# A linear attention with routed experts: new unit order, values spread by group, an early start, and 23 small expert tiles

## The chip, the core and the metric

The kernel runs on one core of a Trainium2 chip. A core has five engines with a queue each: TensorE (PE) multiplies, VectorE (DVE) and ScalarE (ACT) work on elements, GpSimd (POOL) issues here the indirect transfers, and SyncE (SP) all other transfers. They wait for each other through semaphores only. SBUF and PSUM have 128 partitions; PSUM has eight banks of 512 fp32 columns. The metric is device time in microseconds of one execution. Before the change it was 562.37 us, median of 3 runs (561.12 to 566.45).

## The reference

8192 tokens (32 sequences of 256) of width 128. First a gated linear attention of 16 heads, with 4 key and 8 value columns each, then a mixture of 8 experts, of which each token takes two:

```
state = state * exp(log_sigmoid(x @ Wg1 @ Wg2) / 16) + k[:, None] * v[None, :]   # per head, along a sequence
o     = einsum(q, state), normalised per head, * silu(x @ Wg + bg), @ Wo
x     = layernorm(x + o)
w, e  = top_2(x @ gate_w.T); w = softmax(w)
y     = sum over the two e of w * (silu(x @ w1[e]) @ w2[e])
out   = layernorm(x + y)
```

## The kernel before

The program has three stages, with every engine's queue written out by hand.

**Units.** Tokens go in 16 units of 512. All tensors of a unit are 128 partitions by 512 tokens. The state of a head is 4 keys by 8 values; it lies in 128 partitions times 4 groups `g` of 512 columns, so that one scan instruction per group runs the recurrence. For this, values must stand once for each key: `spread_values` on SyncE writes the unit's values `vs` to memory and reads them back four times into `kv`, one transfer for each key, each covering all groups. Row numbers are (key, value parity, head). Per unit VectorE computes the decays' minimum (`log_sigmoid_d`, L897), four `keys_values` (L905), four `scan` (L913), four `product` (L923), and for the unit before it `head_gate` (L930), `apply_gate` (L936) and the top two experts; for the unit two before it the routing (`one_hots`, `masks`, `slots`). ScalarE copies the projections out of PSUM (`copy_v` L492, `copy_k` L486, `copy_q`), does the softplus in three steps, and takes two roots: `head_root` makes `hrs` (L530), which `head_gate` waits for. TensorE projects the unit ahead (`values`, `keys`, `queries`, `decays`, `gate_inputs`, all L680), where `values` and `keys` share one bank, so that `keys` waits for `copy_v`; then `variances`, `residual`, `project_o`, and `heads`. GpSimd's `scatter` writes the token rows to the regions of their experts, eight transfers a unit, once `slots` is known. At the start PE, ACT and DVE wait for one semaphore, `const_in`, which counts all four transfers of constants.

**Tiles.** An expert's rows go in tiles of `TS` = 256; 71 tiles are always computed, the last of them empty where the counts are smaller. A table, made partly from the counts of the first 13 units and finished while the first tiles run (`late_table`), gives each tile its first row and expert. In the body of tile s, TensorE turns the rows of tile s+1 (two transposes, L676), multiplies tile s by `w1` (`hidden`, 12 matmuls, L817) and tile s-1 by `w2` (`outputs`, 8 matmuls, 16 records, L832). `hidden` works in a rounded fp32 format with three products: both the rows and the weights are split into a rounded part and a rest. VectorE makes both splits for tile s+1 (`split_rows` L1074 and L1076, `copy_weights` L1063 and L1065), then `fields(s)` (weights and destinations of the rows, four instructions on two elements, L1181 to L1190). ScalarE does `weight_tanh(s)` (L640), `weigh(s-2)` (L632, one instruction for each 128 rows, behind the outputs), `silu(s)` (L620). GpSimd's `give_back` returns each block of 128 rows by its own indirect transfer. The buffers of rows are a ring of four, so `fields(s)` waits until tile s-4 has been returned.

**Groups.** When all is returned, SyncE loads the results in 16 groups, which are summed, normalised and stored.

Of the kernel before, what the change touches and what calls it, by code (L numbers as in the profile page):

```python
# [22 lines left out]
I32 = mybir.dt.int32  # L23
# [5 lines left out]
P = 128  # L29
D = 128  # L30
# [17 lines left out]
TILES = (2 * TOKENS - E) // TS + E  # L48
# [3 lines left out]
RB = 4  # L52
DUMP = E * REGION
# [10 lines left out]
class Step:  # L64


    def __init__(self, i, c, m=2):
        self.i, self.c, self.m = i, c, m

    def __add__(self, k):  # L70
        return Step(self.i, self.c + k, self.m)

    def __sub__(self, k):
        return Step(self.i, self.c - k, self.m)
# [29 lines left out]
def steps(eng, first, loop_from, loop_to, last, m, body):  # L104
# [5 lines left out]
    with eng.Fori(loop_from // m, loop_to // m) as i:  # L110
        for c in range(m):
            body(Step(i, c, m), None)
    for s in range(loop_to, last + 1):
        body(Step(s // m, s % m, m), s)

# [12 lines left out]
def build(nc, x, projections, setup, others, Wg2, w1, w2, out):  # L128
    with ExitStack() as ctx:  # L129
# [89 lines left out]
        cnts = sb("cnts", [P, E], I32)  # L219
        ntf = sb("ntf", [P, E])  # L220
# [4 lines left out]
        used = sb("used", [P, E])  # L225
        texp = sb("texp", [P, TILES])
# [29 lines left out]
        const_in = sem("const_in")  # L256
# [12 lines left out]
        v_out, v_in = sem("v_out"), [sem("v_in0"), sem("v_in1")]  # L269
# [18 lines left out]
        bx_ps, bx_sb, bw_sb = sem("bx_ps"), sem("bx_sb"), sem("bw_sb")  # L288
# [26 lines left out]
        def _(sp):  # L315
# [7 lines left out]
            for dst, src in CONSTS:  # L323
                sp.dma_start(dst, src).then_inc(const_in, 16)
            load_x(Step(0, 1, XB), 1)
            def spread_values(s, k):
# [4 lines left out]
                wait(sp, v_in[s.par], s.half * (DK * 16))  # L331
# [3 lines left out]
                for k in range(DK):  # L335
                    sp.dma_start(kv[k * 2 * H:(k + 1) * 2 * H, s.par], vrows[s.par]).then_inc(v_in[s.par], 16)
# [18 lines left out]
            def load_rows(s, k):  # L355
# [5 lines left out]
                sp.dma_start(xl[:, s.of(RB)], rows[bass.ds(at, TS), :].rearrange("(p t) d -> p t d", p=P)  # L361
# [18 lines left out]
            steps(sp, FULL, -(-FULL // RB) * RB, TILES, TILES - 1, RB, load_rows)  # L380


            for r, q in enumerate(returned):
                sp.wait_ge(q, len(range(r, TILES, RB)) * ST * 16)
# [23 lines left out]
        def _(pool):  # L408
# [27 lines left out]
            def give_back(s, k):  # L436
# [3 lines left out]
                s = s - 2  # L440
                pool.wait_ge(yo_sb, (s.n + 1) * ST)
# [858 lines left out]
```

## Time and profile before

| | us |
|---|---|
| median of 3 runs | 562.37 |
| the profiled execution | 563.09 |
| its span, first to last instruction | 561.2 |
| PE, DVE, ACT, POOL busy | 472.5, 427.5, 352.7, 308.3 |
| units, about | 7 to 250 |
| tiles, about | 251 to 509 |
| groups, about | 515 to 561 |

The busy time of an engine is the time in which at least one of its instructions runs. The profile also gives the idle time before an instruction and what ended it; on the engine that is full, this is time of the kernel. The granted TensorE clock was 0.956 of full speed on average.

### The profile page before, as it was taken

The numbers are of one execution on the slowest core, as the hardware profiler recorded it, in microseconds if no ns is written. First come the engines' busy times: TensorE is split into PE (matmuls) and PEld (weight loads), VectorE is DVE, ScalarE is ACT, GpSimd is POOL, SyncE is SP. The second block draws the span as 40 slices with busy tenths as digits, with TensorE's granted clock in tenths as the row PEclk, the third lists the DMA queues.
The fourth block names the chain that finished last, engine by engine and source line by source line (L and its number), as shares of the span: only waits on it lengthen the run. The fifth ranks groups of instructions, "written<-read, shape, count | busy, mean of one in ns | idle before, by whom it ended". The sixth has DMA issues, their size and how long they took to land. (4 is left out here: it accounts for less than half of the span.)

```text
span 561.2 us, 12836 instructions
## 1 busy us (share of the span) xinstructions
PE 472.5 (84%) x2919; PEld 355.4 (63%) x2920; DVE 427.5 (76%) x1319; ACT 352.7 (63%) x886; POOL 308.3 (55%) x296
## 2 busy tenths in 40 slices
PE   4588888888888888667979999999999999992892
PEld 2244434343333344337979999999999999992330
DVE  0589999999999999986667777777777777770595
ACT  1658888887888888834525555555555555552287
POOL 0000566666666666676766666666666665664021
PEclk9989999999999999976979999999999999997797
DMA  3844666666655554323422222222222222212895
GB/s 124 207 105 141 173 190 177 189 172 195 179 149 145 149 144 131 87 67 123 112 71 76 78 79 83 78 76 80 76 77 77 75 77 69 80 47 67 294 358 180
DMA packets 52909, 70.96 MB, mean 126 GB/s; under 512 B 8431, under 2 KB 31092, under 8 KB 52880
## 3 DMA queue, kind: packets, MB, share of 16 engines
q1 hardware_dynamic: 44240, 53.64, 33.6%
q0 software_dynamic: 8640, 17.00, 9.7%
q8 instruction: 10, 0.16, 0.1%
q14 instruction: 19, 0.16, 0.1%
HBM read 44.03 MB, written 27.49 MB: 127 GB/s over the span
## 5 line engine op out<-in xcount | busy, mean ns | idle before, releaser
L429 POOL DMA_INDIRECT expert_rows<-yres,slot x128 | 149.9, 1171 | 125.8 <-issue 95.1
L444 POOL DMA_INDIRECT expert_out<-yo,fdst x142 | 150.2, 1058 | 86.3 <-ACT yo L632 62.4
L832 PE MATMUL ps<-w2s,kv 128*128 x1136 | 140.9, 278 | 0.0
L832 PEld LDWEIGHTS ps<-w2s,kv 128*128 128x128 f32 x1136 | 135.4, 195 | 0.0
L817 PE MATMUL ps<-xb,state_r 128*128 128x256 f32 x852 | 119.3, 290 | 5.5 <-issue 3.3
L817 PEld LDWEIGHTS ps<-xb,state_r 128*128 128x128 f32 x852 | 107.0, 194 | 5.9 <-issue 5.9
L680 PE MATMUL ps<-xs,wx 128*128 128x512 f32 x160 | 82.6, 620 | 25.6 <-ACT vs L492 24.3
L632 ACT ACTIVATE yo<-ps,fw 128x128 f32<-128x128 f32 x142 | 44.5, 365 | 92.7 <-DVE fdst L1190 39.7
L620 ACT ACTIVATE kv<-ps 128x512 f32<-128x512 f32 x142 | 84.9, 598 | 22.3 <-PE ps L817 9.9
L913 DVE TENSOR_TENSOR_SCAN state<-dec,kv 128x512 f32<-128x512 f32 x64 | 75.9, 1209 | 0.0
L716 PE MATMUL ps<-state,others_c 128*128 128x512 f32 x128 | 67.0, 645 | 9.1 <-DVE state L923 8.8
L680 PEld LDWEIGHTS ps<-xs,wx 128*128 128x128 f32 x160 | 28.7, 195 | 63.5 <-ACT vs L492 37.3
L716 PEld LDWEIGHTS ps<-state,others_c 128*128 128x128 f32 x128 | 22.6, 197 | 50.5 <-DVE state L923 39.4
L1063 DVE CAST state_r<-w1s 128x512 fp32r x71 | 30.8, 434 | 29.9 <-issue 22.4
L1065 DVE TENSOR_TENSOR state_r<-w1s,state_r 128x512 fp32r<-128x512 f32 x71 | 49.3, 694 | 2.4
L905 DVE TENSOR_TENSOR kv<-kv,ks 128x512 f32<-128x512 f32 x64 | 42.2, 682 | 3.1 <-DMA kv<-values 3.1
L923 DVE TENSOR_TENSOR state<-qs,state 128x512 f32<-128x512 f32 x64 | 43.8, 687 | 0.2 <-issue 0.2
L1074 DVE CAST xb<-ps 128x256 fp32r<-128x256 f32 x71 | 30.1, 424 | 16.6 <-PE ps L676 15.4
L676 PE MATMUL ps<-setup_c,xl 128*128 128x128 f32 x142 | 27.5, 276 | 6.0 <-DMA xl<-expert_rows 5.2
L1076 DVE TENSOR_TENSOR xb<-ps,xb 128x256 fp32r<-128x256 f32 x71 | 30.1, 424 | 2.4
L740 PE MATMUL ps<-wo_wogw,go 128*128 128x136 f32 x128 | 20.2, 303 | 11.2 <-DVE go L936 11.2
L874 PE MATMUL ps<-state,setup_c 128*128 128x512 f32 x30 | 17.4, 666 | 12.0 <-DMA w1s<-expert_out 11.8
(124 smaller groups left out, 581.8 us busy)
## 6 DMA issues: line engine op xcount, KB each, us to landing
kv<-values SPq DMA_DIRECT2D x64, 256.0 KB, 4.6
xl<-expert_rows SPq DMA_DIRECT2D x71, 131.0 KB, 2.1
xs<-x SPq DMA_DIRECT2D x16, 256.0 KB, 4.5
values<-vs SPq DMA_DIRECT2D x16, 256.0 KB, 2.0
state<-expert_out SPq DMA_DIRECT2D x16, 256.0 KB, 4.6
w1s<-expert_out SPq DMA_DIRECT2D x16, 256.0 KB, 5.0
out<-yres SPq DMA_DIRECT2D x16, 256.0 KB, 3.1
expert_out<-yo,fdst POOLq DMA_INDIRECT x142, 2.3
```

The source lines that it names most:

```text
L429: pool.indirect_dma_start(out=rows, out_offset=bass.IndirectOffsetOnAxis(ap=slot[:, s % 2, m:m + 1], axis=0), in_=yres[:, s * TL + t, :], ...
L444: pool.indirect_dma_start(out=ybuf, out_offset=bass.IndirectOffsetOnAxis(ap=fdst[:, s.of(RB), t:t + 1], axis=0), in_=yo[:, s.of(RB), t, :] ...
L620: nc.scalar.activation(hb[:, s.par, 2 * b:2 * b + 2, :].rearrange("p f t -> p (f t)"), ps[:, 2 * s.par + b, :], ACT.Silu).then_inc(h_sb, 1)
L632: nc.scalar.activation(yo[:, s.of(RB), t, :], ps[:, 5 + s.par, t * D:(t + 1) * D], ACT.Copy, scale=fw[:, s.of(RB), t:t + 1]).then_inc(yo_s ...
L680: nc.tensor.matmul(bank, wx[:, w, :], xs[:, s.of(XB)], start=True, stop=True).then_inc(done, 1)
L716: mm = nc.tensor.matmul(obank, cen[:, g, :], state[:, s.par, g], start=(g == 0), stop=(g == G - 1))
L817: mm = nc.tensor.matmul(ps[:, 2 * s.par + f // 2, (f % 2) * TS:(f % 2 + 1) * TS], wb1[:, s.par, a, f * P:(f + 1) * P], xb[:, s.par, b, :], ...
L832: mm = nc.tensor.matmul(ps[:, 5 + s.par, t * P:(t + 1) * P], hb[:, s.par, f, t * P:(t + 1) * P], w2s[:, bass.ds(e, 1), f, :].rearrange("p ...
L905: v.tensor_tensor(kv[:, s.par, g], kv[:, s.par, g], ks[:, s.par], ALU.mult).then_inc(kv_sb, 1)
L913: v.tensor_tensor_scan(state[:, s.par, g], dec[:, s.par], kv[:, s.par, g], 0.0, ALU.mult, ALU.add).then_inc(scan_sb, 1)
L923: v.tensor_tensor(state[:, s.par, g], qs[:, s.par], state[:, s.par, g], ALU.mult).then_inc(qst_sb, 1)
L1065: v.tensor_tensor(wb1[:, s.par, 1, :], whole, wb1[:, s.par, 0, :].bitcast(F32), ALU.subtract).then_inc(bw_sb, 1)
```

## The change

Five edits:

- **Order of a unit.** DVE: all four `keys_values` stand before the first `scan`; the routing of the unit two before and `slots` move ahead; `product(1)` stands before `scan(3)`. ACT: `copy_v` and `head_root` ahead of `copy_k`, `row_fields` and `copy_q` moved. PE: `variances` and `queries` ahead of `keys`, `gate_inputs` between the heads.
- **Values by group.** Rows are numbered (value parity, head, key). Each of the four transfers now fills one group, in all 128 partitions, and has its own semaphore; the source row is read once for each key.
- **Start.** `const_in` becomes `proj_in`, `setup_in` and `others_in`. The projection weights are issued second, behind x. TensorE projects values first, waits for the setup, then keys, and so on.
- **Small tiles.** 56 whole tiles (`WHOLE`) are followed by 23 small ones (`HALVES`) of 128 rows. These have one transpose, four plain fp32 `hidden` matmuls on copies without a split, four `outputs` matmuls, one `weigh` and one returned block. The table gets a second late part; `late_table` is spread over tiles 1 to 15.
- **Split rows.** In whole tiles the rounded part of the rows is written by ScalarE (`lead_rows`, semaphore `bh_sb`), between `weigh` and `silu`. VectorE keeps the subtraction, and tile 0 whole.

```diff
+WHOLE = -(-(2 * TOKENS - E * (TS - 1)) // TS) // RB * RB
+HALVES = (2 * TOKENS - E) // P + E - ST * WHOLE
+TILES = WHOLE + HALVES
...
+def row_blocks(s, k):
+    return 1 if (s.late if k is None else k >= WHOLE) else ST
...
+            sp.dma_start(wx[:, WK:WV + 1, :], projections).then_inc(proj_in, 16)
+            sp.dma_start(setup_c[:], setup).then_inc(setup_in, 16)
+            sp.dma_start(wg2[:], Wg2).then_inc(setup_in, 16)
+            sp.dma_start(others_c[:], others).then_inc(others_in, 16)
...
-                for k in range(DK):
-                    sp.dma_start(kv[k * 2 * H:(k + 1) * 2 * H, s.par], vrows[s.par]).then_inc(v_in[s.par], 16)
+                for g in range(G):
+                    sp.dma_start(kv[:, s.par, g, :], vrows[s.par, :, g].unsqueeze(1).to_broadcast([2 * H, DK, UNIT])
+                                 ).then_inc(v_in[s.par][g], 16)
...
+            def lead_rows(s, k):
+                if not has(k, 1, TILES - 1) or row_blocks(s, k) == 1:
+                    return
+                act.wait_ge(bx_ps, s.n + 1)
+                wait(act, h_ps, (s.n - 1) * 2)
+                nc.scalar.activation(xb[:, s.par, 0, :], turned_bank(s, k)[:, 0:TS], ACT.Copy).then_inc(bh_sb, 1)
             def bodyb(s, k):
                 weight_tanh(s, k)
                 weigh(s - 2, None if k is None else k - 2)
+                lead_rows(s + 1, None if k is None else k + 1)
                 silu(s, k)
...
-            for stage in (values, decays, keys, queries, gate_inputs):
...
+            values(Step(0, 0, XB), 0)
+            pe.wait_ge(setup_in, 32)
             nc.tensor.transpose(tbank[0:16, 0:P], wg1, idn).then_inc(wg1t_ps, 1)
+            keys(Step(0, 0, XB), 0)
...
+                    if row_blocks(s, k) == 1:
+                        mm = nc.tensor.matmul(ps[:, 2 * s.par + f // 2, (f % 2) * TS:(f % 2) * TS + P],
+                                              wb1_f[:, s.par, 0, f * P:(f + 1) * P], xh[:, s.par],
+                                              start=True, stop=True)
...
+                if row_blocks(s, k) == 1:
+                    v.tensor_copy(xh[:, s.par], bank[:, 0:P]).then_inc(bx_sb, 1)
+                    return
+                if k == 0:
+                    v.tensor_copy(xb[:, s.par, 0, :], bank).then_inc(bh_sb, 1)
+                dve.wait_ge(bh_sb, s.n + 1)
```

How this moves instructions is seen in three places. First VectorE, the middle of the last unit ahead of the unit loop; before (`gate` is the head gate, `hrs` what it waits for, `go` the gated output):

```order
65 L913 SCALAR_TENSOR_TENSOR state<-dec,kv 128x512
66 L981 TENSOR_TENSOR mask<-oneh 128x32
67 L913 SCALAR_TENSOR_TENSOR state<-dec,kv 128x512 x2
68 L930 TENSOR_TENSOR gate<-gate,hrs 128x512
69 L905 TENSOR_TENSOR kv<-kv,ks 128x512
70 L936 TENSOR_TENSOR go<-ps,gate 128x512
71 L923 TENSOR_TENSOR state<-qs,state 128x512
72 L913 SCALAR_TENSOR_TENSOR state<-dec,kv 128x512
```

and now:

```order
60 L959 TENSOR_TENSOR kv<-kv,ks 128x512
61 L1035 TENSOR_TENSOR mask<-oneh 128x32
62 L967 SCALAR_TENSOR_TENSOR state<-dec,kv 128x512 x3
63 L984 TENSOR_TENSOR gate<-gate,hrs 128x512
64 L1044 TENSOR_REDUCE mask<-mask 128x8
65 L1052 TENSOR_TENSOR sprod<-oneh,ps 128x64
66 L990 TENSOR_TENSOR go<-ps,gate 128x512
67 L977 TENSOR_TENSOR state<-qs,state 128x512 x2
68 L967 SCALAR_TENSOR_TENSOR state<-dec,kv 128x512
```

The fourth `kv` product has moved from behind the head gate to ahead of the scans, and the routing has come forward. Second, ScalarE, the same unit, around the head root (`hln`, `hrs`), before:

```order
58 L492 ACTIVATE vs<-ps 128x512
59 L486 ACTIVATE ks<-ps 128x512
60 L528 ACTIVATE hln<-ps,eps 128x512
61 L530 ACTIVATE hrs<-hln 128x512
62 L508 ACT_TABLE_LOAD
```

and now:

```order
58 L561 ACTIVATE hln<-ps,eps 128x512
59 L563 ACTIVATE hrs<-hln 128x512
60 L519 ACTIVATE ks<-ps 128x512
61 L541 ACT_TABLE_LOAD
62 L544 ACTIVATE gate<-ps,setup_c 128x512
```

The keys' copy stands behind the root. Third, ScalarE in the fourth tile (`yo` is `weigh`, `kv` holds what `silu` writes), before:

```order
329 L640 ACTIVATE fth<-xl 128x2 [waits fchain,rows_in3]
330 L632 ACTIVATE yo<-ps,fw 128x128 [waits field_read,fchain,yo_ps]
331 L632 ACTIVATE yo<-ps,fw 128x128
332 L620 ACTIVATE kv<-ps 128x512 [waits yo_ps,h_ps]
333 L620 ACTIVATE kv<-ps 128x512 [waits h_ps]
```

and now:

```order
332 L677 ACTIVATE fth<-xl 128x2 [waits fchain,rows_in3]
333 L668 ACTIVATE yo<-ps,fw 128x128 [waits field_read,fchain,yo_ps]
334 L668 ACTIVATE yo<-ps,fw 128x128
335 L686 ACTIVATE xb<-ps 128x256 [waits h_ps,bx_ps]
336 L655 ACTIVATE kv<-ps 128x512 [waits yo_ps,h_ps]
337 L655 ACTIVATE kv<-ps 128x512 [waits h_ps]
```

The rounded part of the next tile's rows, `xb`, stands behind `weigh`.

## Rows read from the trace of the kernel before

**Rows 1.** Windows, the middle of the tiles: length, each engine's busy time, clock, DMA.

```profile
308.00:400.00 92.00, 92.00 (x818) 92.00 (x817) 68.06 (x218) 52.37 (x137) 58.51 (x55) 1.00 0.27 78
```

**Rows 2.** Timeline of VectorE in one unit: start, duration, operation, idle before.

```profile
130.55 0.69 DVE L897 SCALAR_TENSOR_TENSOR soft<-ps,soft 128x512 f32<-128x512 f32 x1
131.15 0.68 DVE L905 TENSOR_TENSOR kv<-kv,ks 128x512 f32<-128x512 f32 x1
...
134.24 2.37 DVE L913 TENSOR_TENSOR_SCAN state<-dec,kv 128x512 f32<-128x512 f32 x2
137.54 0.69 DVE L930 TENSOR_TENSOR gate<-gate,hrs 128x512 f32<-128x512 f32 x1 [0.93 <-ACT hrs L530]
```

**Rows 3.** One line's waits, L930 on VectorE: released by, us, times.

```profile
  ACT hrs L530: 13.3, 14
```

**Rows 4.** Timeline of ScalarE in the same unit.

```profile
135.38 0.60 ACT L486 ACTIVATE ks<-ps 128x512 f32<-128x512 f32 x1 [1.29 <-PE ps L680]
...
136.88 0.63 ACT L530 ACTIVATE hrs<-hln 128x512 f32<-128x512 f32 x1
```

**Rows 5.** The start: timelines, and one transfer with KB and us to landing.

```profile
1.17 0.42 SPq L324 DMA_DIRECT2D setup_c<-setup  x1
...
wx<-projections SPq DMA_DIRECT2D x1, 256.0 KB, 3.8
...
9.28 6.85 PE L680 MATMUL ps<-xs,wx 128*128 128x512 f32 x10
...
11.48 0.60 ACT L492 ACTIVATE vs<-ps 128x512 f32<-128x512 f32 x1 [9.48 <-PE ps L680]
...
20.89 1.90 DVE L905 TENSOR_TENSOR kv<-kv,ks 128x512 f32<-128x512 f32 x3 [3.08 <-DMA kv<-values]
...
30.18 0.69 DVE L897 SCALAR_TENSOR_TENSOR soft<-ps,soft 128x512 f32<-128x512 f32 x1
```

**Rows 6.** Timelines of TensorE and VectorE in the first tiles.

```profile
270.98 0.44 PE L676 MATMUL ps<-setup_c,xl 128*128 128x128 f32 x2 [0.90 <-DMA xl<-expert_rows]
...
281.23 0.17 DVE L1189 TENSOR_SCALAR fw<-fwd 128x2 f32<-128x2 f32 x1 [3.23 <-DMA expert_out<-yo,fdst]
...
284.83 2.90 PE L817 MATMUL ps<-xb,state_r 128*128 128x256 f32 x12 [3.26 <-issue]
```

**Rows 7.** Timelines of TensorE, ScalarE and VectorE around one tile in the loop.

```profile
395.67 0.38 PE L676 MATMUL ps<-setup_c,xl 128*128 128x128 f32 x2
395.81 1.63 PE L817 MATMUL ps<-xb,state_r 128*128 128x256 f32 x12
397.28 1.95 PE L832 MATMUL ps<-w2s,kv 128*128 x16
399.06 0.38 PE L676 MATMUL ps<-setup_c,xl 128*128 128x128 f32 x2
...
396.09 0.63 ACT L632 ACTIVATE yo<-ps,fw 128x128 f32<-128x128 f32 x2 [1.30 <-DVE fdst L1190]
396.80 1.28 ACT L620 ACTIVATE kv<-ps 128x512 f32<-128x512 f32 x2
...
396.55 0.42 DVE L1076 TENSOR_TENSOR xb<-ps,xb 128x256 fp32r<-128x256 f32 x1
397.39 0.43 DVE L1063 CAST state_r<-w1s 128x512 fp32r x1 [0.42 <-issue]
397.86 0.69 DVE L1065 TENSOR_TENSOR state_r<-w1s,state_r 128x512 fp32r<-128x512 f32 x1
...
399.17 0.15 DVE L1190 SCALAR_TENSOR_TENSOR fdst<-fsel,xl 128x2 int32<-128x2 f32 x1
```

**Rows 8.** Timelines at the drain of the tiles: TensorE, GpSimd, SyncE's queue.

```profile
505.46 3.74 PE L832 MATMUL ps<-w2s,kv 128*128 x32
...
512.79 0.98 POOL L444 DMA_INDIRECT expert_out<-yo,fdst  x1 [0.30 <-issue]
...
515.04 0.33 SPq L391 DMA_DIRECT2D state<-expert_out  x1
```

More of the change, by code:

```diff
@@ L101, in wait, with steps @@
     eng.wait_ge(sem, value)
-def steps(eng, first, loop_from, loop_to, last, m, body):
+def steps(eng, first, loop_from, loop_to, last, m, body, late=False):
     loop_to -= (loop_to - loop_from) % m
@@ L111, in steps, with upto, upto_ring @@
         for c in range(m):
-            body(Step(i, c, m), None)
+            body(Step(i, c, m, late), None)
     for s in range(loop_to, last + 1):
         body(Step(s // m, s % m, m), s)
+def row_blocks(s, k):
+    return 1 if (s.late if k is None else k >= WHOLE) else ST
+def upto(s, k, more=0):
+    if k is not None:
+        return ST * (k + more) - max(k + more - WHOLE, 0)
+    return s.n + more + WHOLE if s.late else (s.n + more) * ST
+def upto_ring(s, k):
+    if k is not None:
+        return sum(1 if t >= WHOLE else ST for t in range(k % RB, k, RB))
+    return s.turns(RB) + WHOLE // RB if s.late else s.turns(RB) * ST
 def has(s, k, count):
@@ L330, in spread_values @@
                 sp.wait_ge(v_sb, s.n + 1)
-                wait(sp, v_in[s.par], s.half * (DK * 16))
+                wait(sp, kv_sb, (s.n - 1) * G)
                 sp.dma_start(values_at[s.par], vs[:]).then_inc(v_out, 16)
@@ L379, in _ @@
             sp.wait_ge(table_sb, 4)
-            steps(sp, FULL, -(-FULL // RB) * RB, TILES, TILES - 1, RB, load_rows)
+            steps(sp, FULL, -(-FULL // RB) * RB, WHOLE, WHOLE - 1, RB, load_rows)
+            sp.wait_ge(table_sb, 6)
+            steps(sp, WHOLE, WHOLE, TILES, TILES - 1, RB, load_rows, True)
             for r, q in enumerate(returned):
-                sp.wait_ge(q, len(range(r, TILES, RB)) * ST * 16)
+                sp.wait_ge(q, sum(1 if t >= WHOLE else ST for t in range(r, TILES, RB)) * 16)
             yv = ybuf.rearrange("(c p t) d -> c p (t d)", c=2, p=P)
@@ L439, in give_back @@
                     return
-                s = s - 2
-                pool.wait_ge(yo_sb, (s.n + 1) * ST)
+                s, k = s - 2, None if k is None else k - 2
+                pool.wait_ge(yo_sb, upto(s, k, 1))
                 settle(pool)
-                for t in range(ST):
+                for t in range(row_blocks(s, k)):
                     pool.indirect_dma_start(
@@ L447, in give_back @@
                         oob_is_err=False).then_inc(returned[s.of(RB)], 16)
-            steps(pool, *SB, give_back)
+            tiles(pool, 0, RB, give_back)
             for s in range(GROUPS):
@@ L629, in weigh @@
                 act.wait_ge(field_read, s.n + 1)
-                wait(act, returned[s.of(RB)], s.turns(RB) * (ST * 16))
-                for t in range(ST):
+                wait(act, returned[s.of(RB)], upto_ring(s, k) * 16)
+                for t in range(row_blocks(s, k)):
                     nc.scalar.activation(yo[:, s.of(RB), t, :], ps[:, 5 + s.par, t * D:(t + 1) * D], ACT.Copy,
@@ L828, in outputs @@
                 pe.wait_ge(h_sb, (s.n + 1) * 2)
-                wait(pe, yo_sb, (s.n - 1) * ST)
-                for t in range(ST):
+                wait(pe, yo_sb, upto(s, k, -1))
+                for t in range(row_blocks(s, k)):
                     for f in range(FT):
@@ L1049, in body @@
                     v.tensor_copy(cnti[:], early_bank).then_inc(early_sb, 1)
+                apply_gate(s - 1, k1)
+                product(s, k, 0)
+                product(s, k, 1)
+                scan(s, k, 3)
+                top_two(s - 1, k1, 0)
+                slots(s - 2, k2)
+                product(s, k, 2)
+                top_two(s - 1, k1, 2)
                 product(s, k, 3)
-                slots(s - 2, k2)
                 logit_diff(s - 1, k1)
@@ L1199, in bodyb @@
                 late_table(k)
-            steps(dve, 0, 8, TILES - 1, TILES + 1, RB, bodyb)
+            tiles(dve, 0, 4 * RB, bodyb)
             def final_add(s):
```

224 lines of the change are left out of this document (132 added, 92 removed).

## Prediction

> **What bounds the kernel.** The profile was read by windows first, then by the timeline of each engine in one unit, then in one tile. In the middle of the tile loop TensorE is busy for 92.00 of 92 us [rows 1]: tiles are bound there by its work. In the unit loop it is VectorE that runs back to back, with a single hole: a unit starts with the minimum for the decays at 130.55, follows with 512-column products whose starts lie 0.60 apart, and stands idle 0.93 us before the head gate [rows 2]. Who waited for whom adds these holes up: 13.3 us in 14 units, all released by ScalarE's `hrs` [rows 3]. ScalarE is late there because it first stands 1.29 us for the keys' projection [rows 4]. The start, the change from units to tiles, and the drain are each bound by one chain of waits, read below.
>
> **Start.** Before, nothing begins until all four constants have landed. Values are projected at 9.28 and copied at 11.48, 2.2 us later; VectorE then waits 3.08 us for the spread values, so unit 0's decays stand at 20.89 - 3.08 - 0.69 = 17.12, and unit 1's at 30.18 [rows 5]. Now x and the projection weights suffice. The weights are the second issue, where the setup went at 1.17, and took 3.8 us to land: 5.0. The values' copy then starts at about 7.3, keys follow, and the decays' weights after them; ScalarE's three softplus steps end near 14. VectorE still has constants to prepare, so decays begin at 15.1 to 15.4. The spread is issued some 4 us earlier and lands by about 16, so the 3.08 us wait goes. Unit 0's 16 wide instructions take 9.9 us from there: 1 + 4 + 4 of 0.60, four scans at 1.13 to 1.21 apart. Unit 1 begins at 25.3, **4.9 us earlier**. Bounds: 3 (landing as late as 7) and 7 (nothing else in between).
>
> **Unit order.** The new row order leaves durations alone; only the wait changes. Laid out from the decays' start: four products, one-hots and masks put the first scan at 3.3, three scans end the hole's place at 6.7. ScalarE now takes the values' copy and the head root ahead of the keys' copy: without the 1.29 us wait and the 0.5 us copy, `hrs` ends at 136.88 + 0.63 - 1.8 = 135.7, 5.2 us into the unit, 1.5 us before it is wanted. Late next are TensorE's last heads: its output projection can begin at 8.2 and five more wide matmuls end it 0.1 to 0.2 us before VectorE's last product is there, so nothing waits. The values' transfers are issued some 0.7 us earlier in the unit and are covered by 2.7 us of slack. The holes go, and the 0.09 us by which back-to-back rows overlap (130.55 + 0.69 against 131.15 [rows 2]) comes to 14 x 0.09 = 1.2 us. In unit 1 TensorE's heads come behind an idle stretch and run slow, and I leave 0.9 us of wait there. **13.3 + 1.2 - 0.9 = 13.6 us less**, 7 to 15.
>
> **From units to tiles.** POOL scatters the rows of the last units back to back, and only then returns tile 0; tile 4's field on VectorE waits 3.23 us for that, TensorE 3.26, and after so long a gap its clock is low: the 12 hidden matmuls take 2.90 us instead of 1.63 [rows 6, 7]. A gap of 0.90 us just before had left them at full speed [rows 6]. In the new order slots stand two products (2 x 0.60) and a top-two (some 0.7) earlier in the unit, about 1.9 us, and POOL with them. VectorE's wait shrinks to about 1.3, TensorE's below 1, so the slow matmuls (1.3 us, and as much for the outputs) go as well. **5.0 less**; bounds 1.9 (clock still falls) and 6.
>
> **Whole tiles.** 56 of them stay, and their TensorE work is the same: from turn to turn 399.06 - 395.67 = 3.39 us [rows 7]. What moves is the first rounding of the rows from VectorE to ScalarE, behind `weigh`, which waits for the outputs of two tiles back. From the turn at 395.67, ScalarE begins `weigh` at 0.42 and is free at 396.80, that is 1.13 in. A copy of 256 columns is not in the trace; two of 128 columns take 0.63 and two of 512 take 1.28 [rows 7], so one step is 0.32 and 0.64 and between them about 0.42, up to 0.45. It ends at 1.55. VectorE's subtraction follows at 1.60, and from its start to the end of the weights' second half 397.86 + 0.69 - 396.55 = 2.00 pass. With 0.1 for the hand-over the hidden matmuls of the next tile may start 3.70 after the turn. Before, they start at 3.39 + 0.14 = 3.53. As 3.70 is counted from the previous turn, the delay comes in every tile: **period 3.56, +0.17**. For the 48 whole tiles after the gap, **+8.2 us**. Bounds: 0 (a hand-over 0.17 shorter hides it) and +0.33 a tile, 16 us. The Trainium skill ("VectorE: DVE Perf Modes", The TRN2 errata) gives a ScalarE instruction out of PSUM 172 + 256 cycles, 0.36 us; an estimate by that page would cut the term by 48 x 0.06 = 3 us. The trace does not agree with that rule at 128 columns, where it gives 0.25 us and the row 0.32 at least; I keep 0.42.
>
> **Small tiles.** 71 tiles of two blocks were 142; 56 x 2 + 23 are 135. In a small tile plain fp32 takes the place of three rounded products. The outputs' 8 plain matmuls take 399.06 - 397.28 = 1.78 us, so four take 0.89; hidden is four more, 0.89, and one turn 0.07: 1.85 us. Half a whole tile is 1.69. VectorE needs, in its loop, about 0.3 for the copy of rows, the 0.42 before the weights, 0.43 for them and about 0.9 from there over the fields to the next tile (397.86 + 0.61 to past 399.17 [rows 7]): 2.05. Of the 23, eleven stand outside loops, where registers cost less. Mean taken: 2.0, so 23 x 2.0 = 46.0. They replace 63 - 48 = 15 whole ones at 3.39, 50.8: **4.8 less**; bounds 8.3 less (1.85) and 2 more (2.3). POOL returns one block in 1.28 us [rows 8], so it keeps up, and the landing is some 2 us ahead of need.
>
> **Drain.** TensorE ends at 505.46 + 3.74 = 509.20 and the first load of results is issued at 515.04: 5.84 us, of which the last block's return takes 515.04 - 512.79 = 2.25 [rows 8]. POOL has four returns to issue there, each 0.98 + 0.30 = 1.28. With two: weighing 0.5, a queue of 0.7 behind the last but one, 2.25: 3.45. **2.4 less.**
>
> **Sum.** 561.2 - 4.9 - 13.6 - 5.0 + 8.2 - 4.8 - 2.4 = 538.7 of span. The profiled execution took 563.09, 1.9 around its span: **540.6**; it lay 0.7 above the median shown, so I say **540**.
>
> **The rivals.**
> *The rounding chain is hidden* (0.27): the loop keeps 3.39. For it: VectorE now has 0.46 us less to do in each tile, and the overshoot of 0.17 is smaller than the uncertainty of two hand-overs. Against it: `weigh` already begins 0.42 after the turn. 540.6 - 8.2 = 532.
> *Another wait takes the hole's place* (0.13): the unit is closed to within 0.2 us on TensorE, and half of 13.6 comes back: 547. Against it: unit 15, which projects nothing more, has no hole in the old order.
> *Many small instructions* (0.05): a small tile has half the work and as many VectorE instructions; the fields, two elements wide, take twice as long together as the 0.43 copy of the weights. If these fixed parts made a small tile 2.4 us, it is 23 x 0.4 = 9 us more: 549. What the rows show of them is already in the 2.05, so the chance is small. The Trainium skill speaks for it (same page and section): every instruction pays a fixed cost, and tiles should have 512 elements or more.
> *Slower than before* (0.03): the 0.17 us hole in every tile lowers TensorE's clock. At the lower level a tile costs 1.3 + 1.3 us more [rows 6, 7], and the change has 22.5 us in hand, so it decides from nine tiles on; with 20 of 48, 540 + 52 = 592. Against it: the 0.90 us gap, five times longer, did nothing.
> *The new order does less than it says* (0.01): start and holes stay, 558.
>
> **Numbers.** The forecast has 0.51. The likeliest case reaches from 534 to 547 by its own bounds; the range takes in the hidden chain below and the returned wait above: **528 to 552**. About 1% can be told from no change. Faster 0.95, within 1% 0.02, slower 0.03.
>
> **What would show it.** Unit starts 13.2 to 13.3 us apart on VectorE, with no idle before the head gate; TensorE's first projection near 5; the gap behind tile 5 under 1 us with hidden matmuls at 1.6; turns of whole tiles 3.5 to 3.6 apart, TensorE waiting for `state_r` or `xb`; small tiles 1.9 to 2.1 apart; 3.5 us from the last matmul to the first load. I am wrong if turns stay at 3.39 (rival one), or if the hole reappears in front of another VectorE row.

## The result, and the profile after

The changed kernel took **537.74 us** (median of 4 runs, 535.77 to 539.02) against 564.12 for the kernel before on the same chip (4 runs): ratio 0.953, 95% interval 0.947 to 0.959. The forecast was 540 in 528 to 552. The profiled execution took 539.02 with a span of 536.9, 24.3 us less than the 561.2 before.

In the table a turn is the pair of transposes with which TensorE opens a tile's body (one transpose in a small tile).

| from its own trace, us | predicted | measured |
|---|---|---|
| start: unit 1's decays 30.18 → 26.80 | -4.9 | -3.4 |
| units: first turn of the tiles 251.02 → 234.40, less the start | -13.6 | -13.2 |
| units to tiles: first to ninth turn 39.67 → 34.93 | -5.0 | -4.7 |
| 47 whole tiles from the ninth turn on, 3.387 → 3.432 apart | +8.2 | +2.1 |
| small tiles, from the first of their turns on | -4.8 | -2.5 |
| drain, last matmul to first load | -2.4 | -1.8 |
| groups, first load to the end, 46.16 → 45.50 | 0 | -0.7 |

The timeline of VectorE in the unit after the change, start and duration first, beside [rows 2]:

```profile
120.88 0.68 DVE L951 SCALAR_TENSOR_TENSOR soft<-ps,soft 128x512 f32<-128x512 f32 x1
...
124.19 3.45 DVE L967 TENSOR_TENSOR_SCAN state<-dec,kv 128x512 f32<-128x512 f32 x3
127.56 0.67 DVE L984 TENSOR_TENSOR gate<-gate,hrs 128x512 f32<-128x512 f32 x1
...
134.08 0.68 DVE L951 SCALAR_TENSOR_TENSOR soft<-ps,soft 128x512 f32<-128x512 f32 x1
```

The head gate follows the third scan with no idle time, and a unit is 134.08 - 120.88 = 13.20 us. The line's waits, once 13.3 us in 14 times [rows 3], are now:

```profile
  ACT hrs L563: 1.5, 1
```

That one is unit 1's. The start, timelines of TensorE, ScalarE and VectorE, beside [rows 5]:

```profile
4.12 2.08 PE L726 MATMUL ps<-xs,wx 128*128 128x512 f32 x2 [4.12 <-DMA wx<-projections]
...
10.06 5.49 PE L726 MATMUL ps<-xs,wx 128*128 128x512 f32 x6 [0.50 <-DVE eps L947]
15.34 0.43 PE L824 MATMUL ps<-setup_c,others_c 128*128 128x8 f32 x2
...
13.46 0.63 ACT L513 ACTIVATE soft<-soft 128x512 f32<-128x512 f32 x1
...
15.90 0.17 DVE L1067 SCALAR_TENSOR_TENSOR setup_c<-ps,setup_c 128x8 f32<-128x8 f32 x1 [5.92 <-PE ps L824]
...
16.93 0.68 DVE L951 SCALAR_TENSOR_TENSOR soft<-ps,soft 128x512 f32<-128x512 f32 x1
17.52 2.49 DVE L959 TENSOR_TENSOR kv<-kv,ks 128x512 f32<-128x512 f32 x4
...
26.80 0.68 DVE L951 SCALAR_TENSOR_TENSOR soft<-ps,soft 128x512 f32<-128x512 f32 x1
```

Projections begin at 4.12 and the softplus is done at 14.09, but the decays begin at 16.93: VectorE stands 5.92 us for the small gate matmul L824, which comes behind three projections on TensorE.

The first tiles, VectorE and TensorE, beside [rows 6]:

```profile
263.36 0.17 DVE L1298 TENSOR_SCALAR fw<-fwd 128x2 f32<-128x2 f32 x1 [1.73 <-DMA expert_out<-yo,fdst]
...
266.02 1.69 PE L871 MATMUL ps<-xb,state_r 128*128 128x256 f32 x12 [0.92 <-DVE state_r L1124]
```

The waits are 1.73 and 0.92 in place of 3.23 and 3.26, and the hidden matmuls stay at 1.69, where they had been 2.90. The windows give the granted clock (the third number from the end) over those matmuls, before and after: 0.50 is the lower of its two levels, 1.2 GHz, and 1.00 the upper, 2.4 GHz.

```profile
285.00:287.00 2.00, 2.00 (x10) 2.00 (x11) 1.58 (x6) 0.51 (x1) 1.40 (x2) 0.50 0.20 64
...
266.00:268.00 2.00, 1.98 (x17) 1.98 (x18) 1.50 (x9) 0.90 (x3) 1.70 (x2) 1.00 0.23 75
```

Around one whole tile, TensorE, ScalarE and VectorE, beside [rows 7]:

```profile
382.67 0.38 PE L722 MATMUL ps<-setup_c,xl 128*128 128x128 f32 x2
382.81 1.67 PE L871 MATMUL ps<-xb,state_r 128*128 128x256 f32 x12
384.31 1.95 PE L886 MATMUL ps<-w2s,kv 128*128 x16
386.10 0.38 PE L722 MATMUL ps<-setup_c,xl 128*128 128x128 f32 x2
386.23 1.67 PE L871 MATMUL ps<-xb,state_r 128*128 128x256 f32 x12
...
383.11 0.63 ACT L668 ACTIVATE yo<-ps,fw 128x128 f32<-128x128 f32 x2 [1.23 <-DVE fwd L1294]
383.62 0.39 ACT L686 ACTIVATE xb<-ps 128x256 fp32r<-128x256 f32 x1
...
384.11 0.42 DVE L1139 TENSOR_TENSOR xb<-ps,xb 128x256 fp32r<-128x256 f32 x1 [0.61 <-ACT xb L686]
...
385.44 0.69 DVE L1124 TENSOR_TENSOR state_r<-w1s,state_r 128x512 fp32r<-128x512 f32 x1
```

TensorE has no idle time. The copy ends 384.01 - 382.67 = 1.34 after the turn (I had 1.55), and the weights' second half ends at 386.13, 3.46 after it; the next hidden begins at 386.23, 3.56 after it, which is when TensorE would be there anyway. Of the 0.045 us by which a tile is longer, 0.040 lie inside the hidden matmuls, which take 384.31 - 382.81 = 1.50, against 1.47 in [rows 7]; the rest is a single tile of 3.69. The turns that bound a small tile, an early one and one in the loop over small tiles:

```profile
442.06 0.27 PE L722 MATMUL ps<-setup_c,xl 128*128 128x128 f32 x1
...
443.96 0.27 PE L722 MATMUL ps<-setup_c,xl 128*128 128x128 f32 x1
...
458.04 0.27 PE L722 MATMUL ps<-setup_c,xl 128*128 128x128 f32 x1
...
460.51 0.33 PE L722 MATMUL ps<-setup_c,xl 128*128 128x128 f32 x1 [0.27 <-DMA xl<-expert_rows]
```

1.90 us for the first, 2.47 for the second. The last whole tile's outputs end at 440.17 and the last matmul at 487.33; with 1.1 us of small tiles' work that stands ahead of those outputs, the 23 took 48.3 us, 2.10 each.

And the drain, TensorE and GpSimd and the first load, beside [rows 8]:

```profile
486.18 1.15 PE L886 MATMUL ps<-w2s,kv 128*128 x8 [0.25 <-issue]
...
488.60 0.98 POOL L478 DMA_INDIRECT expert_out<-yo,fdst  x1 [0.43 <-issue]
...
491.40 0.33 SPq L425 DMA_DIRECT2D state<-expert_out  x1
```

### The profile page after: what moved, and what is told of

The parts are those of the page before. It is cut to its first block and busy times, and to the rows that moved or that the text cites. A ratio compares the mean times of both kernels' runs of the same rounds, so it can differ in the third digit from the quotient of the medians.

```text
span 536.9 us, 13066 instructions
## 1 busy us (share of the span) xinstructions
PE 472.2 (88%) x2860; PEld 347.0 (65%) x2861; DVE 398.1 (74%) x1303; ACT 363.0 (68%) x958; POOL 312.1 (58%) x289
## 5 line engine op out<-in xcount | busy, mean ns | idle before, releaser
L463 POOL DMA_INDIRECT expert_rows<-yres,slot x128 | 164.4, 1284 | 93.0 <-issue 89.0
L478 POOL DMA_INDIRECT expert_out<-yo,fdst x135 | 139.5, 1034 | 91.2 <-ACT yo L668 67.6
L886 PEld LDWEIGHTS ps<-w2s,kv 128*128 128x128 f32 x1080 | 127.5, 192 | 1.3 <-issue 0.7
L871 PE MATMUL ps<-xb,state_r 128*128 128x256 f32 x672 | 95.2, 291 | 4.4 <-DVE state_r L1124 4.4
L655 ACT ACTIVATE kv<-ps 128x512 f32<-128x512 f32 (+1 forms) x158 | 85.1, 539 | 14.1 <-PE ps L871 5.0
L871 PEld LDWEIGHTS ps<-xb,state_r 128*128 128x128 f32 x672 | 85.0, 192 | 5.1 <-issue 3.9
L1122 DVE CAST state_r<-w1s 128x512 fp32r x56 | 24.3, 434 | 23.4 <-PE ps L871 15.8
L1124 DVE TENSOR_TENSOR state_r<-w1s,state_r 128x512 fp32r<-128x512 f32 x56 | 38.9, 695 | 1.9
L786 PEld LDWEIGHTS ps<-wo_wogw,go 128*128 128x128 f32 x128 | 17.6, 207 | 21.2 <-DVE go L990 21.2
L487 POOL TENSOR_SCALAR yres<-yres,crs,csh 128x128 f32<-128x128 f32 x16 | 7.2, 450 | 35.8 <-DVE csh L1349 35.8
```

Source lines behind the costliest of these rows:

```text
L463: pool.indirect_dma_start(out=rows, out_offset=bass.IndirectOffsetOnAxis(ap=slot[:, s % 2, m:m + 1], axis=0), in_=yres[:, s * TL + t, :], ...
L478: pool.indirect_dma_start(out=ybuf, out_offset=bass.IndirectOffsetOnAxis(ap=fdst[:, s.of(RB), t:t + 1], axis=0), in_=yo[:, s.of(RB), t, :] ...
L655: nc.scalar.activation(hb[:, s.par, 2 * b:2 * b + 2, 0:n], ps[:, 2 * s.par + b, :].rearrange("p (f t) -> p f t", f=2)[:, :, 0:n], ACT.Silu ...
L871: mm = nc.tensor.matmul(ps[:, 2 * s.par + f // 2, (f % 2) * TS:(f % 2 + 1) * TS], wb1[:, s.par, a, f * P:(f + 1) * P], xb[:, s.par, b, :], ...
L886: mm = nc.tensor.matmul(ps[:, 5 + s.par, t * P:(t + 1) * P], hb[:, s.par, f, t * P:(t + 1) * P], w2s[:, bass.ds(e, 1), f, :].rearrange("p ...
L1124: v.tensor_tensor(wb1[:, s.par, 1, :], whole, wb1[:, s.par, 0, :].bitcast(F32), ALU.subtract).then_inc(bw_sb, 1)
```

## The experiments

Twelve kernels ran, each beside runs of the kernel before on the same chip. Intervals are 95%; 0.001 of the ratio is 0.57 us. Profiled spans of one kernel scatter by a us or two (transfers land earlier or later), so the readings below are distances within a trace. Between kernels of the changed family that lie a few us apart, such as e2 or e7 and the changed kernel (ratio 0.947 to 0.959), the intervals of the times overlap: there the statements rest on the traces and not on the medians.

| kernel | median us | before | ratio to before |
|---|---|---|---|
| e1 unit order of before | 553.37 | 565.86 | 0.978 (0.972 to 0.984) |
| e2 start of before | 540.67 | 565.86 | 0.957 (0.952 to 0.962) |
| e7 whole tiles only | 540.84 | 565.86 | 0.954 (0.948 to 0.960) |
| e9 values by key | 538.75 | 565.86 | 0.951 (0.947 to 0.955) |
| e3 rounding on VectorE | 539.72 | 566.15 | 0.954 (0.951 to 0.957) |
| e4 copy in two halves | 537.30 | 566.15 | 0.950 (0.947 to 0.953) |
| e5 gate matmuls early | 534.61 | 566.15 | 0.945 (0.942 to 0.948) |
| e10 copy ahead of weigh | 535.72 | 566.15 | 0.947 (0.944 to 0.950) |
| e11 xb and others at another place | 535.59 | 565.11 | 0.946 (0.943 to 0.949) |
| e12 copy in eight pieces | 545.14 | 565.11 | 0.965 (0.962 to 0.968) |
| e6 small tiles written out | 534.22 | 565.11 | 0.945 (0.942 to 0.948) |
| e8 all that helped | 531.24 | 565.11 | 0.940 (0.937 to 0.943) |

### Order of a unit (e1)

```diff
+                one_hots(s - 2, k2)
                 log_sigmoid_d(s, k)
                 keys_values(s, k, 0)
+                row_diff(s - 2, k2)
                 keys_values(s, k, 1)
-                one_hots(s - 2, k2)
...
                 decay_exp(s, k)
+                row_fields(s - 2, k2)
                 square(s - 1, k1)
```

(and so on: the three lists of a unit's steps as they were.)

> The changed kernel with the order of a unit of before on VectorE, ScalarE and TensorE; all else stays. My theory: the hole before the head gate comes back (0.9 to 1.0 us in 14 units) and the routing stands late again, so both terms come back: units 14.2 us apart instead of 13.20, +13.2 us, and 3.2 us of wait behind tile 5 with slow hidden matmuls, +4.7: 537.7 + 17.9 = 555.6. Rival A: the spread of values by group shares in the hole's going; then units stay under 13.8 apart and the time under 550. Rival B: the gain from units to tiles came from the start and not from the order; then it is +13.2 alone, 551.

**Measured:** units 14.25 us apart again, 200.24 from unit 1 to unit 15 against 186.50: +13.7, in line with the theory, and rival A falls. The other part failed: from unit 15's start to the ninth turn of tiles it is 57.73, against 56.03 with the new order and 60.33 before. The order is worth 1.7 of the 4.3, where I had it all and rival B none, and the time is 553.37, not 555.6. The gap on TensorE behind tile 5:

```profile
277.62 0.17 DVE L1298 TENSOR_SCALAR fw<-fwd 128x2 f32<-128x2 f32 x1 [3.23 <-DMA expert_out<-yo,fdst]
...
280.28 1.69 PE L871 MATMUL ps<-xb,state_r 128*128 128x256 f32 x12 [2.37 <-DVE state_r L1124]
```

VectorE's wait is 3.23 as in [rows 6], but TensorE arrives later and waits 2.37 instead of 3.26, and its hidden matmuls run at full speed. So the slow ones (2.90 for 1.69, and more for the outputs) are spared with or without the new order: at this place gaps of 0.92 (after), 2.37 and 2.49 (e9) left the granted clock at 1.00, and after 3.26 (before) it was 0.50.

### Start (e2, e5)

```diff
             sp.dma_start(setup_c[:], setup).then_inc(setup_in, 16)
             sp.dma_start(wg2[:], Wg2).then_inc(setup_in, 16)
+            sp.dma_start(wx[:, WK:WV + 1, :], projections).then_inc(proj_in, 16)
```

(and so on: the engines' waits for all constants and the order of the first projections, as they were.)

> The changed kernel with the start of before: setup constants ahead of the projection weights, every engine waits for all constants, old order of the first projections. My theory: unit 1's decays come back from 26.80 to about 30.2 and nothing behind absorbs it: 537.7 + 3.4 = 541.1. Rival: the scatter or another engine has its own pace behind and absorbs the start, 537.7 to 538.5.

**Measured:** unit 1's decays at 28.48, not 30.2, so that part of the theory failed, although the time, 540.67, lies near its 541.1. From VectorE's timeline of e2:

```profile
17.06 0.69 DVE L950 SCALAR_TENSOR_TENSOR soft<-ps,soft 128x512 f32<-128x512 f32 x1 [0.42 <-ACT soft L513]
...
19.85 0.69 DVE L958 TENSOR_TENSOR kv<-kv,ks 128x512 f32<-128x512 f32 x1 [0.90 <-DMA kv<-values]
21.00 0.69 DVE L958 TENSOR_TENSOR kv<-kv,ks 128x512 f32<-128x512 f32 x1 [0.46 <-DMA kv<-values]
28.48 0.68 DVE L950 SCALAR_TENSOR_TENSOR soft<-ps,soft 128x512 f32<-128x512 f32 x1
```

The decays begin where they did before (17.06, 17.12), but the wait for the values is 0.90 + 0.46 in place of 3.08 [rows 5]: with a semaphore for each group two products run while the others land. Of 3.4 us at the start 1.7 belong to the spread, and the new order of loads gives the rest. That rest differs from one execution to the next. In the nine other traces that have the start of after unchanged, unit 1's decays were at 25.62 to 26.64 in seven (e1, e3, e6, e7, e9, e10, e11) and at 23.59 and 23.63 in e4 and e12, where nothing in the units was edited; after, at 26.80, was the latest of the ten, and their median is 26.1. In e4, where a trace with the early start can be read, TensorE, ScalarE and VectorE are:

```profile
9.65 2.84 PE L727 MATMUL ps<-xs,wx 128*128 128x512 f32 x6 [0.50 <-DVE eps L948]
...
12.11 0.63 ACT L513 ACTIVATE soft<-soft 128x512 f32<-128x512 f32 x1
...
13.71 0.68 DVE L952 SCALAR_TENSOR_TENSOR soft<-ps,soft 128x512 f32<-128x512 f32 x1
```

The same six matmuls take 2.84 us and not 5.49: apart from the first of them they start 0.43 apart in e4 and 0.86 apart in after. So the gate matmul is at 12.33 in e4 and at 15.34 in after. The granted clock reads 1.00 over both stretches, so this trace doesn't show what sets their pace.

```diff
-            pe.wait_ge(setup_dve, SET_UP)
-            for stage in (decays, queries, gate_inputs):
-                stage(Step(0, 0, XB), 0)
             pe.wait_ge(others_in, 16)
             nc.tensor.matmul(ps[:, 6, 0:E], tri_f[:, P:2 * P], gw, start=True, stop=True).then_inc(gw_ps, 1)
+            pe.wait_ge(setup_dve, SET_UP)
+            decays(Step(0, 0, XB), 0)
             pe.wait_ge(gw_sb, 1)
             nc.tensor.matmul(ps[:, 7, 0:DE], wot, idn_gw, start=True, stop=True).then_inc(wogw_ps, 1)
+            queries(Step(0, 0, XB), 0)
+            gate_inputs(Step(0, 0, XB), 0)
```

> The changed kernel with the two small matmuls on the gate constants ahead of the first projections of decays, queries and gate inputs, the decays between the two. My theory: VectorE waits 5.92 us at the start for the first of these matmuls and not for ScalarE; moved up, unit 0's decays begin when ScalarE's softplus is done (14.1) and not at 16.9: 2.5 us less, 535.2. Rival A: the constants themselves land late, or the spread values are not there before 16: 1 us less or none, 536.7 to 537.7. Rival B: TensorE's heads or ScalarE are then the late ones in unit 1, and the wait before the head gate grows by what the start gave: 537.7.

**Measured:** 534.61. VectorE in e5:

```profile
10.34 0.17 DVE L1068 SCALAR_TENSOR_TENSOR setup_c<-ps,setup_c 128x8 f32<-128x8 f32 x1 [0.23 <-PE ps L821]
...
14.25 0.69 DVE L952 SCALAR_TENSOR_TENSOR soft<-ps,soft 128x512 f32<-128x512 f32 x1 [1.20 <-ACT soft L513]
14.86 2.48 DVE L960 TENSOR_TENSOR kv<-kv,ks 128x512 f32<-128x512 f32 x4
...
24.13 0.68 DVE L952 SCALAR_TENSOR_TENSOR soft<-ps,soft 128x512 f32<-128x512 f32 x1
30.56 0.69 DVE L985 TENSOR_TENSOR gate<-gate,hrs 128x512 f32<-128x512 f32 x1
```

Now ScalarE's softplus ends the wait, the values are there at 14.86, and unit 1 begins at 24.13, 2.67 earlier than in after. Its head gate doesn't wait either. Both rivals fall. The two can be compared: the projections ahead of the softplus have the slow pace in both, and the softplus is done at 14.09 in after and at 14.22 in e5. At the quick pace of e4 the old place of the gate matmul cost less: decays at 13.71, 0.97 behind the softplus, where after has 2.84.

### Values by key (e9)

```diff
-                for g in range(G):
-                    sp.dma_start(kv[:, s.par, g, :], vrows[s.par, :, g].unsqueeze(1).to_broadcast([2 * H, DK, UNIT])
-                                 ).then_inc(v_in[s.par][g], 16)
+                for k in range(DK):
+                    sp.dma_start(kv[k * 2 * H:(k + 1) * 2 * H, s.par], vrows[s.par]).then_inc(v_in[s.par], 16)
```

> The changed kernel with the rows numbered (key, value parity, head) and the values spread by key, one semaphore a unit, as before. My theory: durations are the same and the landing, though about 1 us later (4.6 against 3.6 us from issue) and wanted in all groups at once, stays covered: unit 0's products at 17.5 need it at 15.6 by the 9.4 us from copy to product of before, later units have 2.7 us of slack: 537.7, within 0.5. Rival: the products wait for the values in every unit, 0.5 us or more a unit, 545 or more; or at the start only, 539 to 540.

**Measured:** 538.75, no difference from the change that can be told. VectorE waits for the values twice, 0.8 us together, and units are 13.2 apart otherwise. With the new start the spread by group is worth less than a us; the 1.7 of e2 are there at the old start only.

### Tiles (e7, e6)

e7 is the kernel before with the new unit order, start and spread; its tiles are untouched.

> The kernel before with the new unit order, values by group and the new start alone; 71 whole tiles, rounding of the rows on VectorE. My theory: 71 tiles at 3.39 in place of 56 at 3.43 and 23 at 2.10 make 15 x 3.39 - 23 x 2.10 = +2.5 us, less 48 x 0.045 = 2.1, and a drain longer by 1.8: 537.7 + 2.2 = 539.9. Rival A: the rounding on ScalarE frees VectorE and is itself what keeps the loop near 3.4 once units end earlier; then turns here are over 3.43 apart and the time is 542 or more. Rival B: small tiles and their table cost as much as they save: 538 or less.

**Measured:** turns 3.387 apart, so rival A falls; 540.84, a ratio of 0.954 that can't be told from the 0.953 of the change. In the traces it can: from the ninth turn to the first load it is 224.36 (224.35 before), against 222.07 in after, so the small tiles and the split of the rows together win 2.3 us there, and rival B falls too. The drain of e7 is 5.84 us, the same as [rows 8].

```diff
-            steps(eng, WHOLE + 2 * RB, WHOLE + 2 * RB, TILES - 1, TILES + 1, RB, body, True)
+            for k in range(WHOLE + 2 * RB, TILES + 2):
+                body(Step(k // RB, k % RB, RB), k)
```

> The changed kernel with the loop over small tiles written out, so that all 23 stand outside loops. My theory: small tiles are 1.89 to 1.90 apart written out and 2.0 to 2.1 in the loop, where table values go through registers; 14 x 0.13 = 1.8 us less, 535.9. Rival: the long ones among them (2.2 to 2.5 us) are waits for rows and code that the loop does not cause, and more code brings more of them: 537.7 to 540.

**Measured:** 534.22. The 13 turns that had stood 1.91 to 2.50 apart in the loop (2.13 on average) are now 1.89 to 1.90 apart; from turn 57 to the last of 79 it is 44.5 us, against 47.6. That is 3.1 less where 1.8 was expected: the long ones (2.35 to 2.50 us, four of them) were the loop's too.

### The rounding chain (e3, e10, e4, e12, e11)

These ask why whole tiles came out at 3.43, neither 3.39 nor 3.56.

```diff
# e3: VectorE rounds
-                lead_rows(s + 1, None if k is None else k + 1)
...
-                if k == 0:
-                    v.tensor_copy(xb[:, s.par, 0, :], bank).then_inc(bh_sb, 1)
+                v.tensor_copy(xb[:, s.par, 0, :], bank).then_inc(bh_sb, 1)
# e10: the copy ahead of weigh
+                lead_rows(s + 1, None if k is None else k + 1)
                 weigh(s - 2, None if k is None else k - 2)
-                lead_rows(s + 1, None if k is None else k + 1)
# e4: xb[:, s.par, 0, 0:P] and [P:TS] in two instructions; e12: in eight of 32 columns
# e11:
-        tfirst = sb("tfirst", [P, 1])
+        tfirst = sb("tfirst", [P, 192])[:, 0:1]
```

> The changed kernel with the rounded part of the rows written by VectorE again; ScalarE's copy is gone. My theory: whole tiles are 3.432 us apart because the copy, behind weigh, makes the subtraction on VectorE late; without it the period is 3.387 as before, 48 x 0.045 = 2.1 us less: span 534.8, time 535.6 by the 537.74 measured. Rival: the loop of now has its 3.432 for another cause, the changed conditions of two kinds of tiles among them, and VectorE with 0.46 us more to do makes it no better: 3.43 or more, 537.7 to 540.

> The changed kernel with ScalarE's copy of the rows ahead of weigh in the tile. My theory: the copy then starts when the turned rows are there, 0.45 after the turn and not 0.95, and the chain gains 0.5 us of slack; the period is TensorE's own 3.387, 2.1 us less, 535.6. Weigh comes 0.4 us later and its rows are wanted only by GpSimd, which has slack. Rival: weigh releases the bank of outputs later, and TensorE's outputs wait for it: 3.43 or more, 537.7 to 542.

**Measured:** e10 has turns 3.427 apart, although its copy starts at 0.50 and ends at 0.89 after the turn, and e3, without the copy, settles at 3.43. So the copy behind `weigh` was not what made tiles longer, and my theory of it fell. That e10's 535.72 lies at the 535.6 of that theory is chance: its turns gave 0.2 us of it. e3 took 539.72; six of its early tiles are 3.66 to 3.85 long, which makes 3.48 on average over the 47.

> The changed kernel with ScalarE's copy of the rows in two instructions of 128 columns, 0.63 us for both by the row of weigh, in place of one of 256 columns, 0.39: 0.24 us longer. My theory: the chain turn, weigh, copy, subtraction, two steps for the weights is the period, with no slack left; it grows by 0.24 in each whole tile: 3.67 us apart, 48 x 0.24 = +11.5, 549. Rival A: the 0.045 us come from something else and the chain has slack of 0.2 or more: 537.7. Rival B, between them: VectorE's wait is counted from the turn of its own tile and the chain has some 0.1 of slack: 3.55, +6, 544.

**Measured:** no change in the time; most turns 3.42 to 3.44, every second to fourth 3.46 to 3.49. The edit was smaller than I priced it: a second copy of 128 columns starts 0.16 after the first, and both end 0.06 later than one of 256. What it shows is that the chain has almost no slack.

> The changed kernel with ScalarE's copy of the rows in eight instructions of 32 columns. Two of 128 columns had followed each other 0.155 us apart and ended 0.05 later than one of 256; eight, at 0.08 to 0.12 each, end 0.4 to 0.6 later. My theory now: the chain turn, weigh, copy, subtraction, weights had 0.05 to 0.1 us of slack in the changed kernel (two halves made single tiles 0.03 to 0.05 longer), so a tile grows by 0.35 to 0.5: 3.8 to 3.9 us apart in whole tiles, 48 x 0.4 = 19 us more, 555 or more. Rival: TensorE does not follow this chain from its own turn; VectorE catches up within its idle 0.6 and 0.44 us and the period stays under 3.5.

**Measured:** 545.14, turns 3.635 apart on average, but by turns 3.85 and 3.43. TensorE in e12:

```profile
399.06 0.38 PE L724 MATMUL ps<-setup_c,xl 128*128 128x128 f32 x2
...
402.49 0.38 PE L724 MATMUL ps<-setup_c,xl 128*128 128x128 f32 x2
403.08 1.66 PE L873 MATMUL ps<-xb,state_r 128*128 128x256 f32 x12 [0.21 <-issue]
...
406.37 0.38 PE L724 MATMUL ps<-setup_c,xl 128*128 128x128 f32 x2
406.51 0.72 PE L873 MATMUL ps<-xb,state_r 128*128 128x256 f32 x4
```

The chain from the turn at 399.06 ends at 403.08, 4.02 later, 0.45 more than TensorE needs; hidden is late by that. But the turn at 402.49 had come on time, so the next chain starts before the delay, and hidden at 406.51 does not wait. **A delay of the chain is paid in every second tile**, half on average. Neither theory had this: mine expected 3.8 to 3.9, the rival under 3.5.

> The changed kernel, every instruction the same; only the one-column tile tfirst is allocated 192 columns wide, so that xb, the rows that TensorE reads in hidden, lies 1024 bytes further on than before the change and not some 260. With the rounding on VectorE, or its copy ahead of weigh, whole tiles stayed 3.43 apart, and each hidden matmul took 288 ns in place of 285. My theory: the 0.04 us are TensorE reading xb from a less even address; period 3.387 again, 48 x 0.04 = 1.9 us less, or the rounding's chain holds a part of it back (3.40). Rival: it is the program (waits, registers, a loop with other code behind it) and stays 3.43, no change in the time.

**Measured:** 535.59. The same instructions now give turns of 3.38 to 3.40 in the first 12 and the last few of these tiles and mostly 3.42 in between, 3.406 on average; in the ten other kernels that have these tiles (all but e7 and e8) none is under 3.41. TensorE in two stretches of e11:

```profile
293.95 1.63 PE L871 MATMUL ps<-xb,state_r 128*128 128x256 f32 x12
295.42 1.83 PE L886 MATMUL ps<-w2s,kv 128*128 x15
...
341.71 1.66 PE L871 MATMUL ps<-xb,state_r 128*128 128x256 f32 x12
343.22 1.95 PE L886 MATMUL ps<-w2s,kv 128*128 x16
```

Hidden takes 295.42 - 293.95 = 1.47 in the first and 1.51 in the second: the loss lies there. With e10's order in addition (e8) turns are 3.387 apart throughout, and one hidden matmul takes 285 ns, as before the change, not 288. The group of hidden in e8, us busy and mean ns behind the bar:

```profile
L873 PE MATMUL ps<-xb,state_r 128*128 128x256 f32 x151 | 20.6, 285 | 0.0
```

So where things lie in SBUF counts. The edit moves more than `xb`: everything that is declared behind `tfirst` lies 764 bytes further on, the table, the ring of rows `xl` and the results `yo` among them. That it is `xb`, which hidden reads, was argued and not shown. Something else counts too, which is gone in e8, probably by e10's order; moving the copy alone did nothing. What meets what in memory was not separated, and e8 differs from e11 in the start and the small tiles as well.

### All that helped (e8)

The edits of e5, e6, e10 and e11.

> All that helped or may help at once: the gate matmuls early (534.6 by itself, against 537.7), ScalarE's copy of rows ahead of weigh, xb 1024 bytes on, and small tiles written out. My theory: 2.5 to 3 us from the start, 1.9 from whole tiles, 1.8 from small tiles: 531 to 532. Rival: only the start counts, 534.6 to 535.5.

**Measured:** **531.24 us**, ratio 0.940 (0.937 to 0.943): it beats both kernels, 34 us under the one before. From the ninth turn to the first load it is 216.07, 6.0 less than in after: 2.1 from whole tiles, 3.1 from small ones, and 0.7 behind the last turn.

## Why the prediction was right, and where it was not

**The bound, and the unit order (-13.6, measured -13.2).** Right, with its mechanism: VectorE runs back to back, 13.20 us a unit, and e1 brings 13.7 back. The wait that I left for unit 1 was 1.47, not 0.9, in a trace with a late start; it is 0.25 in seven others, and e5, e8 and e11 have none.

**The start (-4.9, measured -3.4).** The step that failed is that "keys follow, and the decays' weights after them", and VectorE's constants after those. I took the softplus as the last arrival, but the gate matmul stood behind three projections on TensorE; e5 shows it, with 14.25 in place of 16.93. A wait for two things is priced by the later one, and I had traced only one of them. The size is part luck: with the same start e4 and e12 had unit 1 at 23.6, 6.6 us earlier than before, as their projections ran at the quick pace. (Unit 0 took the 9.9 that I gave it, 9.87; its wide instructions are the 13 of the sum, not 16.)

**Units to tiles (-5.0, measured -4.7).** The sum held, its reason in part. The new order is worth 1.7 us. Most of the rest is the full clock, which e1 keeps with the old order too: TensorE arrives later there, its gap is 2.37 and its matmuls take 1.69. Which of the edits makes it arrive later was not tried. What the traces do show is a part for the split of the rows, which no step had: from unit 15 to the ninth turn it is 57.29 in e3, which is after with the rounding back on VectorE, and 57.39 in e7, against 56.03. There TensorE waits 1.99 us (e7 1.90) for the rows of an earlier tile, where after waits 1.04, and its clock falls at that place. From TensorE's timeline of e3 and its windows:

```profile
252.32 0.44 PE L721 MATMUL ps<-setup_c,xl 128*128 128x128 f32 x2 [1.99 <-DMA xl<-expert_rows]
252.51 2.26 PE L870 MATMUL ps<-xb,state_r 128*128 128x256 f32 x12
...
254.00:256.00 2.00, 2.00 (x11) 2.00 (x11) 1.80 (x8) 0.81 (x3) 1.70 (x2) 0.50 0.29 104
```

**Whole tiles (+8.2, measured +2.1): the mis-sized term.** Rival one, the hidden chain, is what happened (its 532 was too low, because the other terms gave less than I took and the tiles grew by 2.1 for another cause). Two sub-steps failed. First, "is free at 396.80, that is 1.13 in": the row at 396.80 [rows 7] is silu, which waits for matmuls; a row's start is not the time at which its engine is free. The copy starts 0.51 after `weigh`, at 0.95, and lasts 0.39. With the hand-over of 0.10 the chain is 3.56, not 3.70, and TensorE is there at the same moment. Second, "the delay comes in every tile": e12 shows it in every second. With 3.70 right, the term would have been half. The 2.1 that were measured have another cause, which no step had: moving tiles in SBUF takes about half of the longer tile back (e11), and all of it goes with e10's order added (e8).

By the cycles that the Trainium skill ("VectorE: DVE Perf Modes", The TRN2 errata) gives for ScalarE out of PSUM, an estimate is 0.25 us for 128 columns and 0.36 for 256. I had set it aside for the 0.32 of `weigh`. The plain copies took 0.28 (e4) and 0.39 (after), 0.03 above the page at either size. The 0.32 was a wrong reading of 0.63 for two: already before the change one `weigh`, which reads a scale for each partition, takes 0.36, and the second starts 0.27 behind the first. For the plain copy the page was a little nearer than my row.

**Small tiles (-4.8, measured -2.5).** TensorE's 1.85 came out as 1.90 where tiles are written out; VectorE's 2.05 in the loop came out as 2.13, and tiles at the border of whole and small ones took 2.79 and 2.32. "Many small instructions" named the direction, and e6 the place: the loop, not the instructions, since the same ones run at 1.90 outside it.

**Drain (-2.4, measured -1.8).** 4.07 for 3.45: the last return is issued 1.27 after the last matmul and the first load 2.80 behind that, not 2.25; in e6 it is 1.77 and 2.29, the same sum, where I had 1.2 and 2.25. e7, with whole tiles, has the 5.84 of before.

**The sum.** 6.1 too much on one side, 1.5 + 0.4 + 0.3 + 2.3 + 0.6 = 5.1 too little on the other, and 0.7 in the groups: 540.6 stood against a profiled execution of 539.02. That it came so near is in part luck: two errors of 5 and 6 us cancelled.

## What to carry to other kernels

Ask of a wait for two things which comes last, and follow both chains; and take an engine's free time from the end of its work, not from the start of its next row. A chain that is counted from a step which the delay does not move is paid in every second pass, not in each. When an added tile moves others in SBUF and a bound loop grows by one per cent with no wait in it, try their old places before looking for a mechanism. And before a start or an edit is judged by one trace, compare several of the same code: here unit 1 began anywhere from 23.6 to 26.8.

## What the runs showed of the hardware

- A matmul of 128x256 took 285 or 288 ns with the same instruction. A shift by 764 bytes of the SBUF tiles behind `tfirst`, its moving operand among them, changed it, and with that shift it also differed along the loop (3.39 and 3.42 us a tile in one trace, e11).
- A copy of 128 columns out of PSUM by ScalarE took 0.28 us, and the next started 0.16 after it (e4); eight of 32 columns start 0.08 apart and end 0.81 after the first one's start (e12).
- After a gap of 2.37 us (e1) or 2.49 (e9) behind tile 5 TensorE still ran its 12 hidden matmuls in 1.69. Those of tile 1, where it had been busy only in part before, took 2.90 after 2.21 us (before), 2.81 (e1) and 2.66 (e9). And behind an earlier tile, back to back as well, gaps of 1.90 (e7) and 1.99 (e3) were followed by a granted clock of 0.50. The length of the gap alone does not tell.
- At the start TensorE's 128x512 projections began 0.86 us apart at first and 0.43 apart later. The point of change differed between executions of the same instructions: 0.43 first shows at 10.2 us in e4 and at 17.6 in after. The granted clock reads 1.00 there in both.
- The same small tiles took 1.90 us written out and 2.13 in a loop of four.
- GpSimd's scatter stopped once, near the change to tiles, with nothing waited for that the profile shows: for 1.9 to 2.5 us in thirteen of the traces (2.00 in after) and for 4.34 in e9. The 2.34 more in e9 match its ninth turn, which comes 2.3 later behind unit 15.
